# Gated layer: keys projected and rotated ahead of the queries, queries rotated in two halves

**Profile.** How to read it: one execution, slowest core, us unless ns; L and a number is a source line. 1 busy time by engine, 2 the same in 40 slices (tenths; PEclk the granted TensorE clock), 3 DMA queues, 4 the chain that set the end, 5 groups by cost and what they waited for, 6 DMA issues and landing times.

```text
span 2029.9 us, 37737 instructions
## 1 busy us (share of the span) xinstructions
PE 1878.6 (93%) x14840; PEld 1517.7 (75%) x14840; DVE 1329.5 (65%) x2554; ACT 1071.5 (53%) x1912; POOL 805.0 (40%) x1080
## 2 busy tenths in 40 slices
PE   5889996999999999999999999988999979799997
PEld 4767764887888888888888888766777757677765
DVE  6767772556677777777777877655655735767753
ACT  3435552545666656666666666642555544245542
POOL 6799993741333433443343435473000336000001
PEclk8979997989999999999999999998999999889998
DMA  3100000201121211212121212021000111000001
GB/s 110 36 2 3 3 3 15 67 11 35 42 63 52 63 43 52 63 52 63 47 68 53 61 50 58 21 68 47 2 2 2 42 34 42 1 3 3 3 2 42
DMA packets 45679, 72.49 MB, mean 36 GB/s; under 512 B 4768, under 2 KB 14112, under 8 KB 45504
## 3 DMA queue, kind: packets, MB, share of 16 engines
q1 hardware_dynamic: 35248, 52.05, 8.6%
q10 hardware_dynamic: 9776, 17.44, 3.0%
q0 software_dynamic: 480, 0.60, 0.1%
HBM read 67.44 MB, written 2.23 MB: 34 GB/s over the span
## 4 chain that ended last, share of the span: by engine, by line
PE 70%; POOL 14%; DVE 6%; issue 4%; ACT 3%; DMA 2%; ACTq 0%; POOLq 0%; SPq 0%; DVEq 0%
PE PS L1755 47%; POOL dq L838 6%; POOL dq L839 4%; PE PS L2146 3%; PE PS L2017 3%; PE PS L1905 3%; PE PS L1979 2%; PE PS L1961 2%; PE PS L2157 1%; PE PS L2160 1%; PE PS L2158 1%; PE PS L1771 1%; PE PS L1927 1%; PE PS L1999 1%; POOL wC L675 1%
## 5 line engine op out<-in xcount | busy, mean ns | idle before, releaser
L1755 PE MATMUL PS<-wC,xT 128*128 128x256 f32 (+2 forms) x1776 | 296.8, 321 | 10.8 <-DVE xT L1531 4.8
L1055 ACT ACTIVATE fa<-PS 128x384 f32<-128x384 f32 (+1 forms) x384 | 181.5, 526 | 223.6 <-PE PS L1982 222.2
L1755 PEld LDWEIGHTS PS<-wC,xT 128*128 128x128 f32 x1776 | 253.7, 195 | 35.4 <-issue 13.2
L1433 DVE TENSOR_REDUCE small<-PS 128x3 f32<-128x384 f32 (+1 forms) x384 | 213.2, 598 | 68.9 <-PE PS L1961 67.3
L1755 PE MATMUL PS<-wC 128*128 128x512 f32 x768 | 188.6, 401 | 0.7 <-DVE wC L675 0.5
L674 POOL CAST wC<-stage 128x512 fp32r<-128x512 f32 x94 | 63.1, 671 | 300.7 <-PE PS L1755 231.5
L1755 PEld LDWEIGHTS PS<-wC 128*128 128x128 f32 x768 | 143.1, 188 | 47.0 <-issue 15.1
L886 POOL TENSOR_TENSOR wC<-fa,wC 128x512 fp32r<-128x512 f32 x64 | 89.4, 1417 | 191.1 <-ACT wC L1177 191.1
L799 POOL TENSOR_SCALAR small<-small 128x2 f32<-128x2 f32 x34 | 7.6, 224 | 358.8 <-DVE small L1305 318.5
L1755 PE MATMUL PS<-rt,wC 128*128 128x256 f32 x1152 | 147.1, 286 | 2.2 <-ACT fa L1168 2.2
L1755 PE MATMUL PS<-xT,wC 128*128 128x256 f32 x1152 | 149.1, 289 | 0.0
(11 more groups left out here) (279 smaller groups left out, 3991.7 us busy)
## 6 DMA issues: line engine op xcount, KB each, us to landing
fa<-scratch_G ACTq DMA_DIRECT2D x66, 256.0 KB, 4.2
stage<-in_w_l1a_q SPq DMA_DIRECT2D x32, 256.0 KB, 3.5
stage<-in_w_l1a_g SPq DMA_DIRECT2D x32, 256.0 KB, 3.1
stage<-in_w_l1a_o SPq DMA_DIRECT2D x32, 256.0 KB, 3.6
stage<-in_w_l1a_kv SPq DMA_DIRECT2D x17, 256.0 KB, 3.3
stage<-in_w_l2a SPq DMA_DIRECT2D x12, 256.0 KB, 2.8
stage<-in_w_l3a SPq DMA_DIRECT2D x12, 256.0 KB, 2.8
x<-in_x SPq DMA_DIRECT2D x4, 512.0 KB, 10.2
```

Of the source, the lines that this page charges most:

```text
L1055: E.sig(act.activation(V.pt[:, 2 * (i % 2) + j, 0:cols], PS[:, j, 0:cols], ACT.Exp, scale=c["scale"]), "pt")
L1433: E.sig(dve.tensor_reduce(nm[:, o_ % 2, 0:n, h:h + 1].rearrange("p t h -> p (t h)"), PS[:, 2 + j, 0:384 if c["causal"] else 512].rearrange ...
L1755: ins = pe.matmul(dst, a, b_, start=(i == 0 and not begun), stop=(i == len(terms) - 1), skip_group_check=True)
```

**Old kernel.**

| | before |
|---|---|
| median of 3 runs | 2032.34 us (2028.74 to 2035.46) |
| the profiled execution | 2031.76 us, span 2029.9 us |
| TensorE matmul busy | 1878.6 us (93%) |
| TensorE weight load busy (overlaps) | 1517.7 us (75%) |
| VectorE busy | 1329.5 us (65%) |
| ScalarE busy | 1071.5 us (53%) |
| GpSimd busy | 805.0 us (40%) |

**Computes.**

```python
def _L1_attn_ref(hidden_states, Wq, Wk, Wv, Wo, Wg, Win, ...):   # H=32 heads, KVH=8, D=128, CHUNK=128
    q = (hidden_states @ Wq.T).reshape(B, L, H, D)
    k = (hidden_states @ Wk.T).reshape(B, L, KVH, D)
    v = (hidden_states @ Wv.T).reshape(B, L, KVH, D)
    q = _apply_rope(q, cos, sin)
    k = _apply_rope(k, cos, sin)
    ...
    scores = jnp.einsum('bhnid,bhnjd->bhnij', qc, kc)
    decay = jnp.where(causal, jnp.exp(G[..., :, None] - G[..., None, :]), 0.0)
    y_intra = jnp.einsum('bhnij,bhnjd->bhnid', scores * decay, xc)
    ...                                    # state carried between the two chunks
    y = y / rms * gnorm_w
    y = y * (gate * jax.nn.sigmoid(gate))  # gate = hidden_states @ Wg.T
    ...                                    # output projection with Wo
```

**Change tried.** TensorE does the keys at the head of the step, then two heads of queries, which now get a signal of their own, then the norm sums, then the other two heads. VectorE rotates the keys first and the queries in two halves of 512 columns; the keys' rotation takes `lv` as its scratch tile instead of `ltmp`, and where values are copied into `lv` it is awaited first. The scores wait for the second half. ScalarE issues the transfer of the next decay rows behind the norm of the step before instead of in front of it. GpSimd's waits for the queries now name the second signal.

```diff
@@ -86,7 +86,7 @@
     t["tf"] = {s: (0, 4 * SOFTMAX[s]["turns"], 0) for s in soft}
     t["te"] = {s: (0, 2 * SOFTMAX[s]["turns"], 0) for s in soft}
     t["td"] = {s: (0, 2 * SOFTMAX[s]["turns"], 0) for s in soft}
-    for n, k in (("pq", 1), ("pk", 1), ("pg", 1), ("rq", 1), ("rk", 2), ("dex", 2), ("dsel", 1), ("ps", 3), ("mm", 3),
+    for n, k in (("pq", 2), ("pk", 1), ("pg", 1), ("rq", 2), ("rk", 2), ("dex", 2), ("dsel", 1), ("ps", 3), ("mm", 3),
                  ("py", 2), ("ge", 2), ("gl", 1), ("ge1", 1), ("gt", 2), ("sq", 2), ("sqh", 2), ("ql", 2), ("pss", 2), ("lnb", 2), ("rs", 2), ("zz", 2), ("ff", 2),
                  ("fh", 2), ("fl", 2)):
         t[n] = {"l1a": (0, k, 0)}
@@ -918,7 +918,7 @@
                     if b == 1:
                         weights(g - 1, step - 2, "out", 2, *((11,) if g % 2 == 0 else (9,)))
                     if b == 2:
-                        weights(g, step - (3 if g else 2), "pq", 1, 1)
+                        weights(g, step - (3 if g else 2), "pq", 2, 1)
                     if step:
                         lows(step - 1)
                     if b == 0 and g % 2 == 0:
@@ -926,7 +926,7 @@
                     if b == 1:
                         weights(g - 1, step - 2, "out", 2, *((13,) if g % 2 == 0 else (11,)))
                     if b == 2:
-                        weights(g, step - (3 if g else 2), "pq", 1, 3)
+                        weights(g, step - (3 if g else 2), "pq", 2, 3)
                     if g == GROUPS - 1 and b > 1:
                         straight("b2a", 2 * b - 3, 2 * b - 2)
                     if step:
@@ -1188,6 +1188,8 @@
                         E.need("mm", 0)
                         E.sig(act.activation(ldx, lgb[:, 512:1024], ACT.Exp), "dex")
 
+                    def next_rows(b):
+                        E.to(l, g * BATCH + b)
                         E.need("dex", 2)
                         if b < 3:
                             load_rows(g, b + 1)
@@ -1219,6 +1221,7 @@
                         decay(b)
                         if b or not first_group:
                             norm(g * BATCH + (b - 1))
+                        next_rows(b)
                         if b or not first_group:
                             his(g * BATCH + (b - 1))
                         gate(b)
@@ -1622,10 +1625,10 @@
                 def group(g, i):
                     first_group = i is None
 
-                    def rope(dst, src, n):
+                    def rope(dst, src, n, tmp):
 
                         cosv, sinv = lrope[:, 0:1, :], lrope[:, 1:2, :]
-                        dv, tv = (z.rearrange("p (h t) -> p h t", t=SEQ) for z in (dst, ltmp[:, 0:n * SEQ]))
+                        dv, tv = (z.rearrange("p (h t) -> p h t", t=SEQ) for z in (dst, tmp))
                         dve.tensor_tensor(dv, src, cosv.broadcast_to([P, n, SEQ]), ALU.mult)
                         dve.tensor_tensor(tv[0:64], src[64:128], sinv[64:128].broadcast_to([64, n, SEQ]), ALU.mult)
                         E.link(dve.tensor_tensor(tv[64:128], src[0:64], sinv[0:64].broadcast_to([64, n, SEQ]), ALU.mult))
@@ -1639,14 +1642,17 @@
                                 E.need("mm", 0)
                             dve.tensor_copy(dts, DT[:, :, g * GH:(g + 1) * GH])
                             E.link(dve.tensor_copy(wxs, WX[:, :, g * GH:(g + 1) * GH]))
-                        E.need("pq", 1)
-                        E.sig(rope(lq, PS[:, 0:2, :].rearrange("p a (h t) -> p (a h) t", t=SEQ), GH), "rq")
+                        for j in range(2):
+                            E.need("pq", j + 1)
+                            at = slice(j * 512, (j + 1) * 512)
+                            E.sig(rope(lq[:, at], PS[:, j, :].rearrange("p (h t) -> p h t", t=SEQ), 2, ltmp[:, at]), "rq")
 
                     def keys(b):
                         E.to(l, g * BATCH + b)
                         E.need("pk", 1)
-                        E.need("rq", 1)
-                        E.sig(rope(lk, PS[:, 2:3, 0:SEQ], 1), "rk", 1 if g % 2 == 0 else 2)
+                        E.sig(rope(lk, PS[:, 2:3, 0:SEQ], 1, lv), "rk", 1 if g % 2 == 0 else 2)
+                        if g % 2 == 0:
+                            E.need("rk", 1)
                         if g % 2 == 0:
                             both = PS[:, 5, :].rearrange("p (t a d) -> p a t d", t=TT, a=2)
                             dve.tensor_copy(lv.rearrange("p (t d) -> p t d", t=TT), both[:, 0])
@@ -1682,13 +1688,10 @@
 
                     for b in range(BATCH):
                         step = g * BATCH + b
+                        keys(b)
                         queries(b)
-                        if g % 2:
-                            keys(b)
                         if step:
                             finish(step - 1)
-                        if g % 2 == 0:
-                            keys(b)
                         if g == GROUPS - 1 and b == 2:
                             E.to(l, step - 2)
                             E.need("res", 2)
@@ -2105,11 +2108,11 @@
                         E.to(l, g * BATCH + b)
                         weights(b, 4)
                         E.need("mm", 0)
-                        wide(0, wq1[g % 2], b, range(3))
+                        E.sig(wide(0, wq1[g % 2], b, range(2)), "pq")
                         if b or i is not None:
                             norms(g * BATCH + (b - 1))
                         E.to(l, g * BATCH + b)
-                        E.sig(wide(0, wq1[g % 2], b, range(3, GH)), "pq")
+                        E.sig(wide(0, wq1[g % 2], b, range(2, GH)), "pq")
 
                     def keys(b):
                         E.to(l, g * BATCH + b)
@@ -2138,6 +2141,7 @@
                     def scores(b):
                         E.to(l, g * BATCH + b)
                         E.need("rk", 1)
+                        E.need("rq", 2)
                         E.need("mm", 0)
                         q4 = lq.rearrange("p (h t) -> p h t", t=SEQ)
                         for j, (bank, kt, qt) in enumerate(((0, 0, 0), (1, 1, 1), (5, 0, 1))):
```

**Effect.** The kernel now needs 0.5% less time.

The changed kernel takes 2021.62 us (median of 5 runs, 2019.9 to 2025.15) against 2032.34 us of the kernel before (5 runs by then); the ratio is 0.995, with a 95% interval of 0.9938 to 0.9962. The profiled execution has a span of 2019.9 us against 2029.9 us.

The account below looks back on a forecast made before the run. The prediction took TensorE to bound the gated layer, so only its recorded waits could be gained: 3.1, 3.0, 2.4 and 2.2, together 10.7 us. A good third, about 4 us, gave 2028 us, range 2020 to 2035.

Parts of the forecast that it names:

- TensorE sets the pace and its work stays the same: Gated layer: TensorE busy 98.24 and 100.00 us in hundred-microsecond stretches, VectorE 72 to 74; as many matmuls afterwards, reordered.
- the recorded waits, 10.7 us in four rows: TensorE's recorded waits that the change can touch, 10.7 us as a bound; a good third, about 4 us, expected.
- the 2.4 for masked scores: TensorE's second products waiting for the masked scores, 2.4 us, counted in the bound.
- the 3.0 for the low part of the squares: TensorE's norm sums waiting for GpSimd's low part, 3.0 us, counted in the bound.
- the 3.1 for the rotation: TensorE's scores waiting for VectorE's rotation, 3.1 us; most covered, except the first step, where the longest wait, 2.3, may sit.
- The row of 2.2 us: TensorE's output projection waiting for ScalarE's split, 2.2 us; an earlier finish in groups without values helps it.
- The transfer moves and nothing comes of it: The decay rows' transfer moves behind the norm; its consumer comes after the next products anyway, so no gain was counted.
- The scores get farther from the last rotation: With keys first, half a rotation is left after the last query, covering most of the scores' 3.1 us wait.
- side remark: The finish of the step before comes earlier in groups without values, which helps the 2.2 us wait.
- Norm sums gain distance in groups with values: There norm sums stand farther from the squares; elsewhere 12 key matmuls replace 12 query matmuls and nothing changes.
- Halving costs VectorE some 0.6 us a step: VectorE's rotation: four operations of about 1.23 us become eight of about 0.69, covered by its idle quarter.
- The way to slower: Groups with values: late finish delays masked scores; TensorE waits some 0.5 us in half of 32 steps, plus 8 us, 2040 us.

**Why the prediction was right in its direction and too small in its size.**

**Main cause.** In each of the 16 steps in groups without values TensorE passed two gates in the gated layer. The first: the gate projection writes into banks 3 and 4, and waits until ScalarE's logarithm has read the norm sums of the step before out of them; the logarithm stood behind the issues of two transfers, 0.81 us together. This gate opened too late in all 16 steps. The second: the output projection waits for the finish, VectorE's last multiplication for the step before, by way of ScalarE and GpSimd; the finish stood on VectorE behind the whole rotation of queries and keys. This gate opened too late in ten of the 16. The change opens both. The stretch from the norm sums to the first score went from a mean of 8.96 to 8.62 us a step, the one from the first score to the first product from 8.19 to 8.06. That is 5.0 and 2.0 us over 15 steps; with the other steps it is 9.4 us between the first and the last step's scores, of a total of 10.7 us by the medians (2032.34 to 2021.62) and 10.0 in the profiles. The two gates stand one behind the other, and so neither half does much alone. With the transfer moved alone the kernel took 2031.15 us (ratio 0.9985) and the layer gained 1.1 us: half of the time saved at the first gate was lost at the second, whose stretch grew to 8.39 us. With the order alone it took 2032.41 us (0.9993) and the layer gained 3.3: the first stretch stayed at 8.94.

The forecast was 2028 us, a gain of 4; the measured time lies inside its range of 2020 to 2035, but the gain is more than twice as large, and the greater part of it came by a way that the prediction had put at nothing.

Point by point:

- *TensorE sets the pace and its work stays the same: right.* The matmuls are the same number, and the gain is time in which it waited.
- *All that can be gained is the recorded waits, 10.7 us in four rows, and a good third of it, 4 us, will come: wrong as a method.* The list is no bound, and that the medians differ by the same 10.7 us is chance. From 520 to 1280 us, TensorE's rows leave 3.7 us idle before and none after, while the steps' starts give 9.4 us for the whole layer. The rest was under the modelled ends: in this layer a matmul of 256 columns is shown as lasting 283 ns while the next one starts 120 ns after it, so a wait of up to 0.16 us leaves no gap, and one of 0.3 shows as half of that. A delay of 0.13 us in a step is in no row. Of the four named waits, 3.3 us went: all of the 2.2, 1.2 of the 2.4 for masked scores (in the layer's last step), 0.3 of the 3.0 for the low part of the squares; the 3.1 for the rotation lost 0.8 in the steps behind the first and grew by 1.2 in the first.
- *The row of 2.2 us is the output projection waiting for ScalarE's split, and the earlier finish helps it: misread.* It is the gate projection waiting for the logarithm, 0.85 and 1.38 us in two steps. With the transfer moved alone it was gone; with the order alone it stayed at 2.1. So the prediction had a wait at the first gate before it and put it down to the second.
- *The transfer moves and nothing comes of it, for its consumer comes later: wrong, the step that failed.* The consumer was the wrong end to look at. The issue itself takes ScalarE's time, 0.35 and 0.45 us in most steps and 1.3 to 1.9 in four of 66, and it stood in front of the logarithm on which the gates wait. In the two worst steps, with issues of 1.39 and 1.93 us, the stretch to the first score was 9.73 and 10.27 us instead of 8.62. With the transfer moved alone the first stretch fell by 5.5 us over the layer, more than the whole forecast; with everything but the transfer changed, the layer kept 3.3 of its 9.4 us.
- *The scores get farther from the last rotation: true, but not where it paid.* What the shorter tail of VectorE freed was the finish, two engines ahead of the output projection. The prediction had this as a side remark. With the transfer moved, the finish in groups without values starts 0.2 us ahead of the first score in the old order, 0.6 with the keys first and the queries rotated whole, and 1.2 to 2.8 with halves; from the first step's scores to the last step's that is 808.5, 802.4 and 800.2 us. (The kernel with whole queries took 2030.48 us against 2033.76 of the kernel before on the same chip, less of a gain than its 7.1 us in the layer; in its profile the part behind the layer was 5.0 us longer than before, with TensorE 15 us longer at the lower clock, and why is open.)
- *Norm sums gain distance in groups with values: right, but worth little.* They now stand 7.58 us behind the step's first matmul instead of 4.70, and the one wait that this could touch was 0.3 us; the other 2.7 us of that row come behind the last step and stayed. Steps in these groups fell from a mean of 27.51 us to 27.37, most of it in three steps where VectorE or GpSimd ran late.
- *Halving costs VectorE some 0.6 us a step, covered: right.* It cost 0.7 (168.8 us over 30 steps, 5.6 each, against 4.9), and VectorE is busy 78 us in 100 instead of 73.
- *The way to slower, the finish falling behind in groups with values: did not come.* The finish does come later there, 2.8 us ahead of the first score in nearly every step instead of 5.0, but still in time: the stretch from score to product is 8.06 us, as in the other groups.

The Trainium skill warns of this reading: its page "Perfetto Trace Analysis", under "Identifying the Most-Contended Engine", says that the matmuls' busy share is a poor measure of headroom because they are pipelined, and to take the share of peak FLOPs and the weight loads' busy share instead. This case agrees as to the weight loads: from 520 to 1280 us the matmuls' busy time rose by 3.7 us, from 756.30 to 760.00, and that of the weight loads by 8.9, from 632.47 to 641.41.

**What to carry to other kernels.**

Where one engine is busy without a gap, measure its steps by the distance between the starts of the same instruction in successive steps, and compare steps that do the same work: a group that takes 0.1 to 0.3 us more than its sister can hide a wait that no list shows. Issuing a transfer is work of the engine that issues it; what counts is what stands behind the issue in that queue, and here the table load hid it. And before a half of a change is thrown out because it gives nothing alone, look whether the time has moved to the next gate in the same step.

**What the runs showed of the hardware that was not expected.**

- ScalarE's transfer issues and its table load overlap in one order and not in the other. In front of it, two issues, 0.81 us together, push the load of 1.28 us back by 0.91; behind its start (650.99 against 650.97 us) they cost nothing, and the exponential starts when the load ends.
- The issues are uneven: medians of 0.35 and 0.45 us for the first and the second, and 1.29, 1.39, 1.40 and 1.93 us in four of the 66 before (1.40 and 1.49 in two of 66 after). Three of the four before ran beside an issue of a weight transfer by SyncE that started within 0.04 us of it and lasted as long (1.31, 1.40 and 1.43 us); beside the fourth and the two after there was none such, and many issues that ran beside SyncE's were not long. What makes them long stays open.
- The table loads all show as 1283 ns, and the logarithm starts 0.01 us after its load. The Trainium skill, page "ScalarE: Activation LUTs", section "What ACT_TABLE_LOAD costs", gives the same 1283 ns, and a drain of some 1380 ns with it; the drain does not show here.
- Outside the layer the same work takes longer or shorter from profile to profile by up to 5 us, in the order of the time that TensorE spent at the lower granted clock: 61.4 us of 731.0 in the kernel before, 76.5 of 736.1 in the one with whole queries.
